# Softplus as one ScalarE function, gates by tanh, and products moved between VectorE and GpSimd in a fused decoder kernel

## The diff under test

Softplus becomes one ACT function from its own table, each unit of two tiles in one operation; the table of the exponential is loaded behind it. The sigmoid of the gate becomes tanh of half the gate on ACT, an addition of 1 on POOL, and a factor 0.5 in the DVE product `gated`. The norm's mean is a PE product that gives 4 columns instead of 64 x 128, its inverse root a power on POOL, and the result is turned and spread by PE before DVE multiplies. The square goes from DVE to ACT. DVE copies the rows of parts 1 to 4 of `SPREAD`, ACT the first. POOL makes nine products with C, DVE 23. The gate's first product leaves its place between the `ssm` products, and the scratch in the last slot of `wq_sb` is gone, and with it a wait of its transfer. Left out below are the declarations of tiles and semaphores, the bank numbers of `rows_bank` (now 6, 4, 7, 4, 7), and the removed wait.

```diff
@@ -58,16 +58,18 @@
 VALUES_AFTER = (10, 11, 12, 13, 18, 20)
...
-SIGMOIDS_AFTER = ((4, 5, 6), (8, 9, 10), (13, 14, 15), (20, 22, 24))
+TANH_AFTER = (4, 7, 12, 16)
...
-COPIED = (1, 2, 3, 4, 0)
+COPIED = (1, 2, 3, 4)
...
-POOL_Q = (8, 15, 19, 22, 25, 28, 29)
+POOL_Q = (4, 8, 12, 16, 20, 24, 28, 29, 30)
+TIMES_C_AFTER = {1: (0,), 2: (), 3: (1,), 4: (2, 3)}
+GROUPS = 4
 POOL_C_AFTER = {q // 2 + 2: q for q in POOL_Q if q < STEPS - PARTS}
...
+            eng.wait_ge(ms_ok, 1)
+            nc.gpsimd.tensor_tensor(rms_r[:, :], ms[:, :], roots[:, :], ALU.pow).then_inc(rms_ok, 1)

             def dt_times_u(k):
@@ -375,15 +370,10 @@
             def silu_gates(k):

                 cols = slice(UNIT * k, UNIT * (k + 1))
-                eng.wait_ge(sig_ok, k + 1)
+                eng.wait_ge(tanh_ok, k + 1)
+                nc.gpsimd.tensor_scalar(sg[:, cols, :], sg[:, cols, :], 1.0, None, ALU.add).then_inc(tanh_one, 1)
+                eng.wait_ge(tanh_one, k + 1)
                 nc.gpsimd.tensor_tensor(sg[:, cols, :], graw[:, cols, :], sg[:, cols, :], ALU.mult).then_inc(sg_ok, 1)
-
-            def softplus_sum(k):
-
-                eng.wait_ge(z_free, k + 1)
-                eng.wait_ge(ln_ok, k + 1)
-                cols = dt[:, UNIT * k:UNIT * (k + 1), :].rearrange("p c t -> p (c t)")
-                nc.gpsimd.tensor_tensor(cols, cols, sp[:, k, :], ALU.add).then_inc(dt_ok, 1)
...
-            eng.wait_ge(rows_ok, copied(0))
...
-                if i == 5:
-                    softplus_sum(2)
                 if i == 6:
-                    softplus_sum(3)
                     dt_times_u(2)
...
-            for q in POOL_Q[-2:]:
-                states_times_c(q)
+            for q in POOL_Q:
+                if q >= STEPS - PARTS:
+                    states_times_c(q)
...
-            nc.scalar.preload_act_table_set("natural_log_exp_and_others")
-
-
-            eng.wait_ge(ms_full, 1)
-            act(rms_ln[:, :], ms_bank[0:SSM, 0:SEQ], ACT.Ln, bias=eps_rms[0:SSM, :]).then_inc(rms_log, 1)
-            eng.wait_ge(rms_log, 1)
-            act(rms_r[:, :], rms_ln[:, :], ACT.Exp, scale=-0.5).then_inc(rms_ok, 1)
-
-            def softplus_exp(k):
+            eng.wait_ge(ssm_full, 1)
+            act(sq[:, :], ssm_bank[0:SSM, 0:SEQ], ACT.Square).then_inc(sq_ok, 1)
+            nc.scalar.preload_act_table_set("softplus")
+
+            def softplus(k):

                 eng.wait_ge(z_full, k + 1)
-                act(e_bank[k], z_bank[k], ACT.Abs).then_inc(sp_abs, 1)
-                eng.wait_ge(sp_abs, k + 1)
-                act(e_bank[k], e_bank[k], ACT.Exp, scale=-1.0).then_inc(sp_exp, 1)
-
-            def softplus_ln(k):
-                eng.wait_ge(u1_ok, k + 1)
-                to = dt_bank[:, unit_cols * k:unit_cols * (k + 1)] if k < 2 else \
-                    dt[:, UNIT * k:UNIT * (k + 1), :].rearrange("p c t -> p (c t)")
-                act(to, u1[:, k, :], ACT.Ln).then_inc(ln_ok, 1)
-
-            def sigmoid(k, stage):
+                act(dt[:, UNIT * k:UNIT * (k + 1), :].rearrange("p c t -> p (c t)"), z_bank[k],
+                    ACT.Softplus).then_inc(dt_ok, 1)
+
+            def tanh(k):

                 cols = slice(UNIT * k, UNIT * (k + 1))
-                if stage == 0:
-                    eng.wait_ge(graw_ok, gate_copy(UNIT * k) + 1)
-                    act(sg[:, cols, :], graw[:, cols, :], ACT.Exp, scale=-1.0).then_inc(ge_exp, 1)
-                elif stage == 1:
-                    eng.wait_ge(ge_exp, k + 1)
-                    act(sg[:, cols, :], sg[:, cols, :], ACT.Ln, bias=1.0).then_inc(ge_log, 1)
-                else:
-                    eng.wait_ge(ge_log, k + 1)
-                    act(sg[:, cols, :], sg[:, cols, :], ACT.Exp, scale=-1.0).then_inc(sig_ok, 1)
+                eng.wait_ge(graw_ok, gate_copy(UNIT * k) + 1)
+                act(sg[:, cols, :], graw[:, cols, :], ACT.Tanh, scale=0.5).then_inc(tanh_ok, 1)

             def decay(q):

@@ -562,7 +532,7 @@
                     eng.wait_ge(dt_ok, c // UNIT + 1)
                 if q < 4:

-                    eng.wait_ge(z_free, q + 1)
+                    eng.wait_ge(dt_ok, q + 1)
                 elif q - 4 in POOL_Q:

                     eng.wait_ge(scan_ok, q - 3)
@@ -580,11 +550,9 @@
                 act(kt_sb[:, G // 2 * k:G // 2 * (k + 1), :].rearrange("p g t -> p (g t)"), k_bank,
                     ACT.Copy).then_inc(k_ok, 1)

-            def rows_copy(i):
-                eng.wait_ge(rows_full, i + 1)
-                is_c, j = SPREAD[i]
-                act((cbc if is_c else bbc)[:, PART * j:PART * (j + 1), :].rearrange("p n t -> p (n t)"), rows_bank[i],
-                    ACT.Copy).then_inc(rows_ok, 1)
+            def first_rows_copy():
+                eng.wait_ge(dbu0_ok, 1)
+                act(bbc[:, 0:PART, :].rearrange("p n t -> p (n t)"), rows_bank[0], ACT.Copy).then_inc(first_ok, 1)

             def values_copy(to, k, done):

@@ -599,30 +567,19 @@
                     eng.wait_ge(yb_full, c - 1)
                 act(yt[:, c % 2, :], y_bank[c % 2][:, 0:SEQ], ACT.Copy).then_inc(yt_ok, 1)

-            softplus_exp(0)
-            softplus_exp(1)
-            softplus_ln(0)
-            softplus_exp(2)
+            for k in range(UNITS):
+                softplus(k)
+            nc.scalar.preload_act_table_set("exp_and_others")
             eng.wait_ge(na_ok, 1)
             decay(0)
-            rows_copy(1)
             decay(1)
-            rows_copy(2)
-            softplus_exp(3)
-            rows_copy(3)
-            softplus_ln(1)
+            first_rows_copy()
             decay(2)
-            rows_copy(4)
             decay(3)
-            rows_copy(0)
             for q in range(PARTS, STEPS):
                 decay(q)
-                for k in range(UNITS):
-                    if q in SIGMOIDS_AFTER[k]:
-                        sigmoid(k, SIGMOIDS_AFTER[k].index(q))
-                if q == 4:
-                    softplus_ln(2)
-                    softplus_ln(3)
+                if q in TANH_AFTER:
+                    tanh(TANH_AFTER.index(q))
                 if q in SUMS_COPIED:
                     sums_copy(SUMS_COPIED.index(q))
                 if q in KEYS_COPIED:
@@ -674,6 +631,7 @@
                 act(at_hi[:, g % 2, cols], at_bank[step - g][:, cols], ACT.Copy).then_inc(at_hi_ok, 1)


+            nc.scalar.preload_act_table_set("natural_log_exp_and_others")
             xt_copy(1)
             rstd_of(1)
             values_copy(v_hi, 1, v_hi_ok)
@@ -785,45 +743,30 @@
             tap(NC - 1, 3)


-            eng.wait_ge(ssm_full, 1)
+            eng.wait_ge(sq_ok, 1)
...
+            eng.wait_ge(ms_full, 1)
+            nc.vector.tensor_scalar(ms[:, :], ms_bank[:, 0:GROUPS], RMS_EPS, None, ALU.add).then_inc(ms_ok, 1)
+            eng.wait_ge(rms_ok, 1)
+            nc.vector.tensor_copy(rms_of[:, :].rearrange("p (g r) -> p g r", g=GROUPS),
+                                  rms_r[:, :, None].broadcast_to([P, GROUPS, SSM // GROUPS])).then_inc(rms_rows, 1)
             eng.wait_ge(ssm_raw, 1)
-            nc.vector.tensor_tensor(sq[0:SSM, :], ssm[0:SSM, :], ssm_bank[0:SSM, 0:SEQ], ALU.mult).then_inc(sq_ok, 1)
+            eng.wait_ge(rms_full, 1)
+            nc.vector.tensor_tensor(ssm[0:SSM, :], ssm[0:SSM, :], ms_bank[0:SSM, SEQ:2 * SEQ], ALU.mult).then_inc(ssm_ok, 1)
+
             def gates(n):

...
                 eng.wait_ge(g_full, last)
                 eng.wait_ge(u_ok, NC)
-                nc.vector.tensor_scalar(graw[:, first:last, :].rearrange("p c t -> p (c t)"),
...
-                                        ALU.max).then_inc(graw_ok, 1)
-
-            gates(0)
-            eng.wait_ge(rms_ok, 1)
-            nc.vector.tensor_tensor(ssm[0:SSM, :], ssm_bank[0:SSM, 0:SEQ], rms_r[:, :], ALU.mult).then_inc(ssm_ok, 1)
-
-            def softplus_one(k):
-                eng.wait_ge(sp_exp, k + 1)
-                nc.vector.tensor_scalar(u1[:, k, :], e_bank[k], 1.0, None, ALU.add).then_inc(u1_ok, 1)
-
-            def softplus_err(k):
-
-                eng.wait_ge(u1_ok, k + 1)
-                nc.vector.scalar_tensor_tensor(out=sp[:, k, :], in0=u1[:, k, :], scalar=1.0, in1=e_bank[k],
-                                               op0=ALU.subtract, op1=ALU.subtract).then_inc(err_ok, 1)
-
-            def softplus_max(k):
-
-                eng.wait_ge(err_ok, k + 1)
-                nc.vector.scalar_tensor_tensor(out=sp[:, k, :], in0=z_bank[k], scalar=0.0, in1=sp[:, k, :],
-                                               op0=ALU.max, op1=ALU.subtract).then_inc(z_free, 1)
-
-            def softplus_sum(k):
-                eng.wait_ge(z_free, k + 1)
-                eng.wait_ge(ln_ok, k + 1)
-                nc.vector.tensor_tensor(dt[:, UNIT * k:UNIT * (k + 1), :].rearrange("p c t -> p (c t)"),
-                                        dt_bank[:, unit_cols * k:unit_cols * (k + 1)], sp[:, k, :],
-                                        ALU.add).then_inc(dt_ok, 1)
```

(175 more changed lines are left out.)

## The computation

```python
x, gate = (proj[..., :D_IN], proj[..., D_IN:])          # D_IN = 1024
x = silu(causal_conv4(x))
ssm = x @ W_x.T                                         # 64 columns: ts 32, B 16, C 16
ts, Bm, Cm = rms_forward(ts), rms_forward(Bm), rms_forward(Cm)   # each times rsqrt(mean of squares + 1e-6)
dt = softplus(ts @ W_dt.T + b_dt)
A = -exp(A_log)
def step(state, inp):                                   # 128 steps in time, state 1024 x 16
    dt_t, B_t, C_t, u_t = inp
    dA = exp(dt_t[..., None] * A)
    state = state * dA + (dt_t * u_t)[..., None] * B_t[:, None, :]
    return state, einsum('bdn,bn->bd', state, C_t)
y = scan(step) + x * D
y = y * silu(gate)
return y @ W_out.T
```

## Where the time went without the edit

| | |
|---|---|
| time, 3 runs | 177.5 us median (177.14 to 178.26) |
| profiled execution | 177.44 us, its slowest core's span 175.7 us |
| spans of the 8 cores | 173.6 to 175.7 us |
| busy of the span | PE 155.2 us (88%), POOL 115.9 (66%), ACT 114.5 (65%), DVE 106.1 (60%) |

### One profiled run, no edit

The page is one execution under the profiler, slowest core; times in us unless marked ns, Lnnn a source line. Parts: engine busy times, 40 slices in busy tenths (PEclk is TensorE's granted clock), DMA queues, the critical chain, the costliest instruction groups (busy, mean ns, idle before and its releaser), DMA issues.

```text
span 175.7 us, 3053 instructions; the slowest of 8 cores (173.6 to 175.7 us)
## 1 busy us (share of the span) xinstructions
PE 155.2 (88%) x1065; PEld 132.6 (75%) x1065; DVE 106.1 (60%) x201; ACT 114.5 (65%) x340; POOL 115.9 (66%) x89
## 2 busy tenths in 40 slices
PE   5799986998869778497999979999999999999993
PEld 5689785998854434374658979898989999978893
DVE  4358459999999999989450324414243333465462
ACT  2275669997999999847017738594959484654330
POOL 5002204499999999998102996889699979749200
PEclk9999999999999999979999999999999999999999
DMA  4799959999999999500025990077889760000001
GB/s 67 238 308 288 368 131 120 286 393 328 336 343 339 317 332 336 228 0 0 6 66 144 280 293 4 0 233 244 269 218 263 235 218 0 0 0 4 0 0 60
DMA packets 6476, 32.05 MB, mean 182 GB/s; under 512 B 861, under 2 KB 1533, under 8 KB 3902
## 3 DMA queue, kind: packets, MB, share of 16 engines
q1 hardware_dynamic: 6462, 31.87, 59.3%
HBM read 31.58 MB, written 0.28 MB: 181 GB/s over the span
## 4 chain that ended last, share of the span: by engine, by line
PE 52%; POOL 22%; issue 7%; DMA 6%; ACT 6%; DVE 4%; SPq 1%; POOLq 0%; DVEq 0%
PE bank L1076 16%; POOL dbu L416 13%; DMA w_big<-in_w_x_in 6%; PE bank L1068 6%; PE bank L1070 5%; PE bank L1069 5%; POOL ch L395 5%; PE bank L1276 4%; PE bank L1285 2%; ACT bank L574 2%; PE bank L1215 2%; POOL sg L379 2%; PE bank L1106 1%; POOL dtu L373 1%; PE bank L1115 1%
## 5 line engine op out<-in xcount | busy, mean ns | idle before, releaser
L440 POOL TENSOR_TENSOR w_big_lo<-w_big,wd_hi 128x2048 fp32r<-128x2048 f32 (+1 forms) x9 | 37.1, 4122 | 17.0 <-ACT wd_hi L655 17.0
L574 ACT ACTIVATE bank<-dt,na 128x127 f32<-128x127 f32 x128 | 39.2, 358 | 0.0
L416 POOL TENSOR_TENSOR dbu<-dtu,bbc 128x1024 f32<-128x1024 f32 x14 | 33.0, 2369 | 0.5 <-ACT bbc L586 0.5
L1076 PEld LDWEIGHTS bank<-xt,wq_sb 128*128 128x128 f32 x256 | 29.8, 192 | 1.0 <-issue 0.5
L850 DVE TENSOR_TENSOR_SCAN bank<-bank,dbu 128x512 f32<-128x512 f32 x25 | 30.1, 1218 | 0.1
L1076 PE MATMUL bank<-xt,wq_sb 128*128 128x128 f32 x256 | 30.0, 275 | 0.0
L1214 PEld LDWEIGHTS bank<-ident,ch 128*128 128x128 f32 x112 | 13.2, 147 | 17.2 <-DVE ch L865 8.9
L1214 PE MATMUL bank<-ident,ch 128*128 128x128 f32 x112 | 17.7, 288 | 8.1 <-POOL ch L395 5.4
L647 ACT ACTIVATE pr<-sm,nmx 128x128 f32<-128x128 f32 x32 | 12.5, 390 | 16.5 <-DVE nmx L934 16.5
L865 DVE TENSOR_TENSOR ch<-bank,cbc 128x512 f32<-128x512 f32 x25 | 16.7, 673 | 0.0
L944 DVE TENSOR_TENSOR pt_lo<-bank,pt_hi 128x512 fp32r<-128x512 f32 (+1 forms) x9 | 5.7, 630 | 15.8 <-ACT pt_hi L667 15.8
(11 more groups left out here) (169 smaller groups left out, 333.3 us busy)
## 6 DMA issues: line engine op xcount, KB each, us to landing
w_big<-in_w_d SPq DMA_DIRECT2D x8, 1024.0 KB, 11.8
wq_sb<-in_w_q SPq DMA_DIRECT2D x8, 1024.0 KB, 14.3
w_big<-in_w_x_in SPq DMA_DIRECT2D x4, 512.0 KB, 8.5
w_big<-in_w_gate SPq DMA_DIRECT2D x4, 512.0 KB, 13.1
w_kv<-in_w_k SPq DMA_DIRECT2D x4, 512.0 KB, 10.7
wo_sb<-in_w_out SPq DMA_DIRECT2D x1, 2048.0 KB, 15.7
w_kv<-in_w_v SPq DMA_DIRECT2D x1, 2048.0 KB, 20.4
w_kv<-in_w_a SPq DMA_DIRECT2D x1, 1024.0 KB, 7.0
```

The lines of the kernel that those rows point to most:

```text
L416: nc.gpsimd.tensor_tensor(dbu[:, i % DBU_SLOTS, :].rearrange("p (n t) -> p n t", n=2 * PART), dtu[:, c, None, :].broadcast_to([P, 2 * PART ...
L440: nc.gpsimd.tensor_tensor(wd_lo[:, s, heads], wd_sb[:, s, heads], wd_hi[:, g % WD_HI_SLOTS, heads].bitcast(F32), ALU.subtract).then_inc(wd ...
L574: last = act(bank[q % 4][:, SEQ * n + 1:SEQ * (n + 1)], dt[:, c, 1:], ACT.Exp, scale=na[:, c, PART * j + n:PART * j + n + 1])
L1076: ins = mm(to, w(k), m(k), start=k == 0, stop=k == KT - 1)
```

## A guess before measuring

DVE and POOL, both hardly idle in the scans, must both gain. DVE's 4.3 us saved less a 2.8 us later first scan, with POOL's additions mostly fitting, gives 177.5 - 0.7 = 176.8 us, range 174.2 to 179.6.

## Timing with the edit

Slower: a run takes 1.3% more time than it did.

The kernel became slower: the ratio of its time to that of the kernel before is 1.0129, 95% interval 1.0089 to 1.0170, which is 2.3 us on 177.5, to 179.8 us. The profiled execution took 179.85 us, the span of its slowest core is 178.1 us.

What follows compares the result with a forecast made beforehand.

Steps and rivals of the forecast that it cites:

- The prologue: Stretch before the scans: first scan at 30.9 us, 2.8 later than before; POOL's double products at about 32.4, 2.7 earlier.
- the products of `ssm`: Prologue, after the last silu: with the gate's first product moved away, about 0.65 us comes free.
- the norm's longer path: Prologue, DVE to POOL, to DVE, to PE, to DVE: estimated to give back 0.5 us.
- What DVE loses: Behind the first scan: seven softplus operations and two C products fewer, 4.3 us; scans end 1.0 to 1.5 us earlier.
- What POOL gains: During the scans: two products at 1.28, four additions at no more than 0.73, less two sums at 0.73: plus 4.0 us.
- Its last product with C: POOL, end of the scans: up to 1.3 us later, with a third C product at its very end.
- The step that failed: End of the scans: POOL ends its last C product 2.2 us ahead of DVE, so its added work mostly fits.
- The rival that the prediction named: Scans: POOL sets the pace, 4.0 us offset by only a few tenths, about 180.5 us; slower by over 1%: 0.26.
- POOL's early start: Start of POOL's double products: about 32.4 us, 2.7 earlier; the rival case has it fail to come.

## Review

### Why the prediction was wrong

The forecast was 176.8 us, 0.7 us faster; measured was a ratio of 1.0129, about 179.8 us. The main cause of the slowdown is the work that the change puts on GpSimd (POOL), which in the kernel before was already busy without a break from 35.1 to 81.2 us: above all the four additions of 1 to the tanh, 0.85 us each and 3.4 us in all. With the additions left out, the median span of a core of the changed kernel was 173.8 us where that of the kernel before was 174.2; and the kernel before with four such additions and nothing else became slower by a ratio of 1.0158 (1.0123 to 1.0193), 2.8 us.

- **The prologue.** The first scan was put at 30.9 us and POOL's double products at 32.4; they came at 31.14 and 32.53. Right in sum, but in part by luck, as two terms were mis-sized, both to the late side and by 0.8 us together: the products of `ssm` ended 0.4 us earlier, not 0.65, and the norm's longer path cost 1.1 us rather than 0.5 (from the last `ssm` product to the normed rows 2.29 us before, 3.39 after), as the power on 128 x 4 elements alone took 1.05 us on POOL. What made up for the rest lies between the normed rows and the first scan, which the forecast did not price step by step.
- **What DVE loses.** The forecast took 4.3 us off DVE's work behind the first scan, for an end of the scans 1.0 to 1.5 us earlier. At scan 16 DVE was 1.27 us ahead of the kernel before. Right, up to there; the last scan ended 1.5 us later than before (85.29 against 83.82).
- **What POOL gains.** The forecast was 4.0 us more behind the double products' start; 4.5 us came (two products with C at 1.27, four additions at 0.85 where at most 0.73 was allowed, less two sums at 0.73). Right in kind, 0.5 us short, all of it the additions. Its last product with C was to end up to 1.3 us later, the third one at the end apart; it ended 2.7 us later (85.62 against 82.93).
- **The step that failed** is the last: "Today it ends its last one 2.2 us ahead of DVE, so this mostly fits." POOL's end was taken as its slack. The 2.2 us lie between the end of POOL's last product with C (82.93 us) and the start of DVE's last (85.1), but POOL's was wanted earlier: in the kernel before PE already stood idle for it,

```profile
81.67 1.26 POOL L395 TENSOR_TENSOR ch<-ch,cbc 128x512 f32<-128x512 f32 x1 [0.46 <-DVE ch L850]
```

```profile
82.99 1.16 PE L1215 MATMUL bank<-ch,ident 128*128 128x128 f32 x8 [0.56 <-POOL ch L395]
```

and for POOL's products with C before it 5.4 us in all. So there was no slack, inside the stage or at its end. Each product with C on POOL is an item in a loop: POOL's product, PE's sums in order, the turning back of the sums, the gated product on DVE in order, the next scan. As POOL had no idle time inside the stage, work put ahead of a product makes it late at once, not at the end. In the changed kernel the product of step 12 ended 5.0 us behind its scan, PE idled 2.60 us for it, and DVE 2.21 us behind scan 16; over the stage DVE's waits for PE rose from 0.5 to 3.1 us (median of the cores), and the lead of 1.27 us became a lag of 1.6 one scan later.
- **TensorE's clock** was not in the forecast. In or just behind PE's longer idle stretches (2.60 and 3.28 us, and 2.38 in the kernel before) the granted clock fell to half (1.2 of 2.4 GHz): near 57 us and again near 78 us on the slowest core, where the kernel before had one fall, near 74 us. Two matmuls of 512 columns then took 1.91 us instead of 1.02, and all that is behind them in the loop waits. With small matmuls put into these stretches the falls in the scans went, DVE's wait behind scan 16 was 0.7 instead of 2.2 us, and the median span of a core was 1.1 us above that of the kernel before instead of 2.3. The Trainium skill tells in "TensorE: Matmul & The Clock Gate", section "HAM oscillation — how this bites in real kernels", of a kernel in which PE's waits for a transfer let the clock fall, so that each next round starts at the lower clock. The trace here agrees, with another engine as what PE waits for.
- **Other explanations.** DVE's in-order wait as such is not the cause: with the gated products one scan later it idled 0.9 us less and the kernel was no faster. The place of the products in POOL's order is worth about 0.3 us, within the scatter: with the two late ones put ahead of the gate's work, a core's median span was 2.0 us above the kernel before instead of 2.3. The two products with C more on POOL are worth 0.85 us or less: with seven as before it was 1.45 us above, a gain that is within the scatter too, and with nine but without the additions the changed kernel was no slower than the kernel before. These parts overlap and do not add up.

The rival that the prediction named, POOL setting the pace of the scans, with about 180.5 us, is in its main point what happened. Its number came close by another sum, though: POOL's early start, which it took as failing, did come, and what it brought, 2.55 us, was used up by the 4.5 us and by the fall of the clock, which the rival did not have.

What stays open: how the 2.3 us of core span divide between late products at the full clock and the fall of the clock, since the kernel with the small matmuls has an interval that overlaps that of the changed kernel, and the kernel before was not run with them. Whether the addition and the gate's product done together by DVE would cost less wasn't tried.

### What to carry to other kernels

That an engine ends its stage early doesn't show that it has slack: look for idle time ahead of its instructions, and follow each of its results to who waits for it in order, before putting work on it. Here the profile before had the sign: POOL without idle time, and PE 5.4 us idle for POOL's products. Work moved from an engine that is nearly full to another that is nearly full is paid for at the receiver's price; here 4.3 us saved on DVE were more than used up by 4.5 us on POOL. A test that adds the suspected cost alone to the old kernel is cheap and told most here.

### What the runs showed of the hardware

- On GpSimd an addition of a constant to 128 x 256 elements, with one input tensor, took 0.85 us, longer than a product of two tensors of that size, 0.73 us, in two kernels. By the Trainium skill, "GPSIMD Engine Reference", section 3.1, the two-input operation is bound by its reads at about 2.6 cycles an element and the best loop takes about 1.8. Who concludes from this that an operation with one input is the cheaper goes wrong here, and the measurement decides.
- A power of 128 x 4 elements on GpSimd took 1.05 us.
- ACT's softplus on 128 x 256 elements took 0.38 us, and the loading of each of the two tables around it 1.28 us, the first wholly hidden by the norm.
- DVE's copy of 128 x 512 elements from PSUM took 0.69 us; ACT's 0.57.
